# A three-stage decoder layer: x of later batches brought in as 32x32 blocks, the passage between the stages reordered, and the last output norm a tile later

## Chip, cores and metric

The kernel runs on one core of one Trainium2 chip. The metric is the device time of one execution in microseconds (us); lower is better.

## What is computed

A decoder layer on x of 4 batches x 512 positions x 512 features, in float32, with a context of 512 positions x 256 features: linear attention with a decay, cross-attention to the context, a gated feed-forward network, each followed by a residual and a layer norm. Cut to what matters:

```python
q, k, v = (silu(x @ W).reshape(b, n, 16, 32) for W in (Wq, Wk, Wv))
# chunks of 128 positions, per head, state S carried from chunk to chunk
scores = einsum('bchd,bshd->bhcs', q, k) * D          # D: decay within the chunk
o = einsum('bhcs,bshd->bchd', scores, v) + (q @ S) * q_decay
S = chunk_decay * S + einsum('bshd,bshe->bhde', k * k_decay, v)
o = group_rmsnorm(o * sigmoid((x @ Wg1) @ Wg2)) @ Wo  # norm per head
x1 = layernorm(x + o)
att = softmax((ctx @ Wq2.T + bq) @ (ctx @ Wk2.T + bk).T)   # 512 x 512, both sides from the context
x2 = layernorm(x1 + x1 @ att.T)
f = silu-gated product of x2 @ gate_w, x2 @ up_w;  y = layernorm(x2 + f @ down_w)
# gate_w, up_w, down_w are rounded to float8 first; two scales per column
```

## The kernel before, in words

Every float32 product is made of three TensorE matmuls on high and low parts (`hi*hi`, `lo*hi`, `hi*lo`). ScalarE makes the high part from the float32 value, another engine subtracts it to make the low part. Each engine runs a list of stages written by hand (`heads`, `outputs_and_values`, `last_batch`), and within one engine nothing overtakes. Nearly all transfers are issued by SyncE on one queue, in program order.

Phase 1 is the linear attention. Batch 0 starts alone. A loop then runs `heads(b, b+1)` and `outputs_and_values(b, b+1)` for b = 0, 1, 2; one turn takes 68.1 us in the trace, and the first begins near 40 us. `heads` goes over four groups g of four heads: scores on PE (L1411), `probs` on VectorE (L1556), next q and k projections (L1375), the state (L1431), `values` c = 0..3 on PE (L1340, L1345), `turned_back` (L1598) and `ot` (high part on ScalarE, `ot_lo` on VectorE, L1602), `q_decay` (L1212) and `norm_factors` (L1218, L1220) on GpSimd. The x of the next batch is loaded as four tiles of 128 positions (`load_x`, L1073) behind `scores(b, 1)`. In g = 2, PE turns these tiles against the identity (L1361, one group of four ahead of each `values`), ScalarE copies the result from PSUM as `xt_hi` (L1275), VectorE makes `xt_lo` from PSUM (L1542). In g = 3, `q(b+1, 0)` on PE reads them.

Beside that, the nine `prep` stages of a batch round the feed-forward weights of a third of the columns to float8: two VectorE operations on `magic` (L1533, L1536), then an add (L1195) and a subtract (L1201) on GpSimd.

The last batch is merged with the cross-attention of batch 0: the passage, `last_batch`, from about 240 us to 324 us. Its `("X", ...)` stages are those of phase 2: `weights`, `ctx`, `qk`, `en` (scores), `soft` (the softmax's scaling, VectorE L968 and L970), `x1t`, `at` (turns of the attention matrix), `xm` (attention times x1, L746), `x2t`, `squares` and `norms` (column norms of the rounded weights: squares on ScalarE L670 and GpSimd L616, sums by 96 PE matmuls of one column, L739), `scales`. `out` c (L1455) is the Wo product of tile c.

Phase 2 runs `pipeline_with_tails` for i = 0..3: twelve `inner_tile` stages f (gate and up matmuls L831; `th` on ScalarE, `tu` L1002 and `fu` L1007 on VectorE, `fu_lo` on GpSimd L631), four `down_tile` stages (L845, `stats3`, `norm3` L1016), and between them the cross-attention of batch i+1 in a fixed table, with `ct_lo` (L943) and the loads of x1 in 32x32 blocks (`x1b`, L562), which VectorE turns in place (L939). `tail(i-1)` ends the norm of the batch before (statistics of tile 3, norms of tiles 2 and 3). It is called in the list of stages of one batch:

```python
if f == 0 and i > 0:
    tail(i - 1)
```

## Time and profile before

| what | value |
|---|---|
| median of 3 runs | 651.21 us (651.06 to 651.35) |
| the profiled execution's own time | 651.26 us |
| its span in the trace | 649.5 us |
| TensorE busy | 620.2 us, 95% |
| GpSimd busy | 332.2 us, 51% |
| VectorE busy | 436.9 us, 67% |

The span runs from the first to the last instruction that the trace shows; 1.76 us of the profiled execution lie around it. A timeline's row gives start and length, then engine, line, operation, output and inputs, and a count where like instructions were joined. Square brackets name the idle time of that engine just before, and who ended it. In groups, the idle time of all members stands behind the second bar.

### The profile page before, as it was taken

What the parts mean: (1) busy time and instruction counts of PE and PEld (TensorE: products, weight loads), DVE (VectorE), ACT (ScalarE), POOL (GpSimd) and SP (SyncE); (2) the same over time, 40 slices, a digit from 0 to 9 for tenths busy, and PEclk for the clock granted to TensorE, in tenths of its full rate; (3) what the DMA queues carried; (4) which work ended last, traced back from release to release, by engine and by line L of the source; (5) the groups of instructions that cost most, each with busy time, mean ns of one, the idle gap of its engine ahead of it and who ended that gap; (6) DMA issues with size and microseconds to landing.
All of it is one profiled execution on the core that took longest, in us unless ns stands there. A gap on an engine that the chain in (4) does not pass through costs nothing.

```text
span 649.5 us, 11871 instructions
## 1 busy us (share of the span) xinstructions
PE 620.2 (95%) x4436; PEld 392.8 (60%) x4436; DVE 436.9 (67%) x780; ACT 211.4 (33%) x422; POOL 332.2 (51%) x337
## 2 busy tenths in 40 slices
PE   5999999999999999859999999999999899999996
PEld 3876787768767786637845565445654455544444
DVE  4758866886778777797877854578544786445424
ACT  6343331343134303445434511236111453113310
POOL 3169674868576957676452242542334421335333
PEclk9999999999999999998989999999999999999999
DMA  6603302321223133512261240120511000000001
GB/s 211 178 18 99 98 34 98 112 81 48 97 78 116 34 112 80 167 50 33 99 120 27 34 97 2 65 33 0 97 32 48 16 0 1 0 32 33 0 1 65
DMA packets 65247, 41.33 MB, mean 64 GB/s; under 512 B 46272, under 2 KB 49088, under 8 KB 65216
## 3 DMA queue, kind: packets, MB, share of 16 engines
q1 hardware_dynamic: 64016, 40.40, 22.4%
q10 hardware_dynamic: 1200, 0.53, 0.3%
q8 instruction: 18, 0.29, 0.2%
q14 instruction: 13, 0.11, 0.0%
HBM read 32.53 MB, written 8.39 MB: 63 GB/s over the span
## 4 chain that ended last, share of the span: by engine, by line
PE 87%; DVE 8%; ACT 1%; issue 1%; POOL 1%; DMA 1%; POOLq 0%; DVEq 0%; ACTq 0%
PE bank L831 22%; PE bank L1375 15%; PE bank L845 13%; PE bank L746 10%; PE bank L1386 7%; PE bank L1455 6%; PE bank L1340 3%; PE bank L1411 3%; PE bank L1345 2%; PE bank L761 2%; PE bank L1395 1%; PE bank L1421 1%; PE bank L1361 1%; PE bank L1438 1%; DMA wdn<-in_L_attn_Wq_dram 1%
## 5 line engine op out<-in xcount | busy, mean ns | idle before, releaser
L831 PE MATMUL bank<-x2t_hi,wgu 128*128 128x512 f16 x384 | 146.7, 382 | 2.4 <-DVE fu L1007 2.4
L831 PE MATMUL bank<-x2t_lo,wgu 128*128 128x512 f16 x384 | 146.5, 382 | 0.0
L631 POOL TENSOR_TENSOR fu_lo<-fu,fu_hi 128x512 f16<-128x512 f32 x48 | 56.2, 1171 | 129.6 <-ACT fu_hi L706 129.4
L845 PE MATMUL bank<-wdn,fu_hi 128*128 128x512 bf16 (+1 forms) x204 | 73.5, 367 | 0.0
L845 PE MATMUL bank<-wdn,fu_lo 128*128 128x512 bf16 (+1 forms) x204 | 73.5, 367 | 0.0
L712 ACT ACTIVATE th<-bank,tanh_scale 128x512 f32<-128x512 f32 x48 | 32.9, 686 | 120.7 <-PE bank L831 120.5
L831 PEld LDWEIGHTS bank<-x2t_hi,wgu 128*128 128x128 f16 x384 | 37.7, 98 | 51.0 <-issue 5.3
L1218 POOL TENSOR_TENSOR rs<-ss_e,neg_half 128x16 f32<-128x16 f32 x16 | 48.5, 3032 | 34.6 <-DVE ss_e L1593 34.6
L831 PEld LDWEIGHTS bank<-x2t_lo,wgu 128*128 128x128 f16 x384 | 37.8, 98 | 43.1 <-issue 1.1
L1195 POOL TENSOR_TENSOR raw<-raw,magic 128x512 f32<-128x512 f32 x36 | 51.1, 1418 | 16.8 <-DVE magic L1536 16.8
L1002 DVE SCALAR_TENSOR_TENSOR tu<-th,bank 128x512 f32<-128x512 f32 x48 | 32.7, 681 | 25.4 <-ACT th L712 25.4
L1007 DVE SCALAR_TENSOR_TENSOR fu<-bank,fuse_scale,tu 128x512 f32<-128x512 f32 x48 | 36.1, 751 | 11.0 <-PE bank L831 10.2
L1556 DVE TENSOR_TENSOR probs<-bank,decay 128x512 f32<-128x512 f32 x64 | 39.7, 682 | 4.0 <-PE bank L1411 4.0
L1045 DVE TENSOR_TENSOR y<-bank,down_b 128x512 f32<-128x512 f32 x15 | 10.4, 692 | 45.1 <-PE bank L845 45.1
L600 POOL TENSOR_TENSOR ve<-mv,eps_tile 128x1 f32<-128x1 f32 x32 | 9.8, 307 | 56.8 <-DVE mv L1024 40.9
L706 ACT ACTIVATE fu_hi<-fu 128x512 f16<-128x512 f32 x48 | 29.9, 623 | 10.8 <-DVE fu L1007 10.8
L845 PEld LDWEIGHTS bank<-wdn,fu_hi 128*128 128x128 f16 x204 | 20.0, 98 | 21.4 <-issue 0.8
L1201 POOL TENSOR_TENSOR wgu<-raw,magic 128x512 f32 (+1 forms) x24 | 30.9, 1288 | 3.8 <-POOL raw L1195 3.3
L845 PEld LDWEIGHTS bank<-wdn,fu_lo 128*128 128x128 f16 x204 | 20.0, 98 | 20.6
L1375 PE MATMUL bank<-xt_hi,wq_hi 128*128 128x512 f32 x64 | 27.4, 429 | 1.5 <-DVE xt_lo L1542 1.5
L746 PE MATMUL bank<-att_hi,x1t_hi 128*128 128x512 f32 x64 | 26.8, 418 | 1.3 <-DVE x1t_lo L948 1.0
L1602 DVE TENSOR_TENSOR ot_lo<-og,ot_hi 128x512 fp32r<-128x512 f32 x16 | 20.3, 1267 | 11.3 <-ACT ot_hi L1318 11.3
(197 smaller groups left out, 1408.5 us busy)
## 6 DMA issues: line engine op xcount, KB each, us to landing
xy<-in_x_dram SPq DMA_DIRECT2D x32, 256.0 KB, 4.2
x_scratch<-xy SPq DMA_DIRECT2D x16, 256.0 KB, 2.4
x1n<-x_scratch SPq DMA_DIRECT2D x16, 256.0 KB, 2.9
out_dram<-y SPq DMA_DIRECT2D x16, 256.0 KB, 2.0
raw<-in_L_ffn_gate_w_dram SPq DMA_DIRECT2D x12, 256.0 KB, 2.8
raw<-in_L_ffn_up_w_dram SPq DMA_DIRECT2D x12, 256.0 KB, 2.8
raw<-in_L_ffn_down_w_dram SPq DMA_DIRECT2D x12, 256.0 KB, 2.6
x1b<-x_scratch SPq DMA_DIRECT2D x48, 64.0 KB, 2.5
```

The lines of the kernel that those rows point to most:

```text
L631: nc.gpsimd.tensor_tensor(fu_lo[:, f, :], fu[:, f % 2, :], fu_hi[:, f, :], ALU.subtract).then_inc(flo_done, 1)
L712: nc.scalar.activation(th[:, f % 2, :], bank[f % 2][:], ACT.Tanh, scale=tanh_scale[:, f:f + 1]).then_inc(th_done, 1)
L746: mm = nc.tensor.matmul(out_, a(k), bb(k), start=(k == 0 and q == 0), stop=(k == len(ks) - 1 and q == 2))
L831: mm = nc.tensor.matmul(bank[first_bank + f % 2][:], wgu[:, w, k, f * P:(f + 1) * P], xt[:, k, :], start=(k + q == 0), stop=(k == K - 1 an ...
L845: mm = nc.tensor.matmul(bank[4 + t % 2 + h][:, cols], fa[:, f, t * P:(t + 1) * P], wdn[:, f, cols], start=(f + q == 0), stop=(f == FT - 1 ...
L1007: nc.vector.scalar_tensor_tensor(out=fu[:, f % 2, :], in0=bank[2 + f % 2][:], scalar=fuse_scale[:, f:f + 1], in1=tu[:, f % 2, :], op0=ALU. ...
L1195: nc.gpsimd.tensor_tensor(piece, piece, magic[:, r % 2, :], ALU.add).then_inc(raw_added, 1)
L1218: nc.gpsimd.tensor_tensor(rs[:, g, :], ss_e[:, g, :], neg_half[:], ALU.pow).then_inc(rs_ready, 1)
L1375: mm = nc.tensor.matmul(bank[n % 2][:], wt["w" + name][:, k, g * P:(g + 1) * P], xt[:, k, :], start=(k + i == 0), stop=(k == K - 1 and i = ...
L1386: mm = nc.tensor.matmul(bank[n % 2][:], xt[:, k, t * P:(t + 1) * P], wt["wv"][:, k, :], start=(k + i == 0), stop=(k == K - 1 and i == 2))
L1455: mm = nc.tensor.matmul(bank[6 + c % 2][:], ot[:, k, c * P:(c + 1) * P], wt["wo"][:, k, :], start=(k + i == 0), stop=(k == K - 1 and i == 2))
L1556: nc.vector.tensor_tensor(probs[:, :, j, :], bank[SC_BANK[j]][:].rearrange("p (c s) -> p c s", c=C), decay[:, g, j, :].unsqueeze(1).to_bro ...
```

## The change

**x of batches 1 to 3.** `load_x` gives way to `load_x_blocks`: 16 transfers of 64 KB, each with pieces of 32 floats, where there were four of 256 KB; the four waits for the stores of the tiles' last use stand ahead of all. VectorE turns the blocks in place, 512 columns at a time (`x_turn`, k = 0, 1 at the end of g = 1 and k = 2, 3 in g = 2). ScalarE copies `xt_hi` from SBUF, after the projection `k(b, 3)` and the turn; GpSimd makes `xt_lo`; PE has no turn and waits for `xt_done` for each k in `q(b+1, 0)`. The `prep` stages move within the batch.

**Last output norm.** `tail` has two parts: part 0, behind `inner_tile` 0, makes the statistics of tile 3 and the norm of tile 2; part 1, behind `inner_tile` 1, makes the norm of tile 3.

**The passage.** The cross-attention's weights are turned at g = 1 of the last batch. `ctx` stands a tile earlier, `qk` after `probs` of the last group, `prep` 6, 7 and 8 stand around `out` 0. `out_part` issues 9 of the 12 matmuls of `out` 0 and of `out` 1 (k = 0..2) ahead of the turns of the attention matrix, and `out` 0 and 1 keep three each. The scaling in `soft` goes from VectorE to ScalarE (in phase 2's loop too). ScalarE's squares wait for `prep` 5, or all of them, each for itself. `norms` stands ahead of `out` 3 and `scales` ahead of `stats` 3.

```diff
@@ heads, outputs_and_values
-                        st.append(("prep", b, (2, 5)[g // 2]))
+                        st.append(("prep", b, (2, 4)[g // 2]))
...
+                    if g == G - 2 and nb is not None:
+                        st += [("x_turn", nb, k) for k in range(2, K)]
...
-                    st += [("gated", b, g), ("k_turned",) + later, ("norm_factors", b, g), ("prep", b, (1, 3, 4, 6)[g])]
+                    st += [("gated", b, g), ("k_turned",) + later, ("norm_factors", b, g)]
+                    if g != 2:
+                        st.append(("prep", b, (1, 3, None, 5)[g]))
+                    if g == 1 and nb is not None:
+                        st += [("x_turn", nb, k) for k in range(2)]
@@ last_batch
-                    ("X", "x1t", 2, 3), ("X", "x1t_lo", 2, 3), ("prep", b, 7), ("turned_back", b, g), ("ot", b, g),
-                    ("X", "at", 0, 1), ("X", "at", 2, 3), ("prep", b, 8),
-                    ("out", b, 0), ("stats", b, 0), ("X", "squares", 0), ("X", "xm", 0),
+                    ("X", "x1t_lo", 0, 1), ("norm_factors", b, g), ("X", "en", 2, 3), ("out_part", b, 0),
+                    ("X", "soft", 2, 3), ("out_part", b, 1), ("X", "x1t", 2, 3), ("X", "x1t_lo", 2, 3),
+                    ("turned_back", b, g), ("ot", b, g),
+                    ("X", "at", 0, 1), ("X", "at", 2, 3), ("prep", b, 6),
+                    ("out", b, 0), ("stats", b, 0), ("prep", b, 7), ("X", "squares", 0), ("X", "xm", 0), ("prep", b, 8),
...
-                    ("out", b, 3), ("X", "x2t", 2, 3), ("stats", b, 3), ("norm", b, 2), ("X", "norms"), ("norm", b, 3),
-                    ("X", "scales")]
+                    ("out", b, 2), ("stats", b, 2), ("norm", b, 1), ("X", "x2t", 0, 1), ("X", "norms"),
+                    ("out", b, 3), ("X", "x2t", 2, 3), ("X", "scales"), ("stats", b, 3), ("norm", b, 2), ("norm", b, 3)]
@@ pipeline_with_tails and VectorE's tail
-                        if f == 0 and i > 0:
-                            tail(i - 1)
+                        if f < 2 and i > 0:
+                            tail(i - 1, f)
...
-                    norm3(i, C - 2)
-                    norm3(i, C - 1)
+                    norm3(i, C - 2 + part)
@@ ScalarE: softmax scaling, squares, xt_hi
-                        act.wait_ge(prep_done, 1 + B * PREP)
+                            act.wait_ge(prep_done, 1 + (B - 1) * PREP + 6 if n < SQ_RAW else 1 + B * PREP)
...
+                            nc.scalar.activation(att[:, m, :], att[:, m, :], ACT.Copy, scale=einv[:, m:m + 1]
+                                                 ).then_inc(att_done, 1)
...
+                            act.wait_ge(pa_ps, pa_result(b - 1, PA_USES - 1))
+                            act.wait_ge(x_turned, K * (b - 1) + t + 1)
+                            nc.scalar.activation(xt_hi[:, t, :], xyb[:, t, :], ACT.Copy).then_inc(xth_done, 1)
@@ SyncE
+                def load_x_blocks(b):
+                    for t in range(C):
+                        sp.wait_ge(x1_stored[t], 16 * b)
+                    for k in range(K):
+                        for q in range(J):
+                            sp.dma_start(xyb[q * HD:(q + 1) * HD, k, :].rearrange("s (r e) -> s r e", e=HD),
+                                         x_blocks[b, k, q]).then_inc(x_blocks_loaded[k], 16)
@@ GpSimd
+                        pool.wait_ge(xth_done, b * C + t + 1)
+                        nc.gpsimd.tensor_tensor(xt_lo[:, t, :], xyb[:, t, :], f32v(xt_hi[:, t, :]), ALU.subtract
+                                                ).then_inc(xt_done, 1)
@@ PE
+                            if name == "q" and g == 0 and not first_batch:
+                                pe.wait_ge(xt_done, xt_read(b, k))
...
+                        for k in range(K - 1):
+                            for i, (ot, wt) in enumerate(((ot_hi, w_hi), (ot_hi, w_lo), (ot_lo, w_hi))):
+                                nc.tensor.matmul(bank[6 + c % 2][:], ot[:, k, c * P:(c + 1) * P], wt["wo"][:, k, :],
+                                                 start=(k + i == 0), stop=False)
@@ VectorE
-                            nc.vector.tensor_scalar(att[:, m, :], att[:, m, :], einv[:, m:m + 1], None, ALU.mult
-                                                    ).then_inc(xp_done, 1)
+                    elif name == "x_turn":
+                        k = a[0]
+                        dve.wait_ge(x_blocks_loaded[k], 16 * J * b)
+                        nc.vector.transpose(xyb[:, k, :], xyb[:, k, :]).then_inc(x_turned, 1)
```

The loop's GpSimd order from group g = 1's norm factors to those of g = 2, before (`raw` and `wgu` are a `prep`, `qd` the decay of q, `rs` and `ogt` the norm factors; register rows belong to the loop):

```order
L1218 TENSOR_TENSOR rs<-ss_e,neg_half 128x16
L1220 TENSOR_TENSOR ogt<-ogt,rs 128x512
L1193 REGISTER_ALU
L1195 TENSOR_TENSOR raw<-raw,magic 128x512
L1201 ISA
L1201 TENSOR_TENSOR wgu<-raw,magic 128x512
L1208 REGISTER_ALU
L1211 REGISTER_ALU
L1212 TENSOR_TENSOR qd<-qf,qdec 128x384
L1217 REGISTER_ALU
L1218 TENSOR_TENSOR rs<-ss_e,neg_half 128x16
L1220 TENSOR_TENSOR ogt<-ogt,rs 128x512
```

And the rows of the changed kernel from the same `qd` on:

```order
L1237 TENSOR_TENSOR qd<-qf,qdec 128x384
L1224 ISA
L1225 TENSOR_TENSOR xt_lo<-xy,xt_hi 128x512
L1224 REGISTER_ALU
L1225 TENSOR_TENSOR xt_lo<-xy,xt_hi 128x512
L1224 REGISTER_ALU
L1225 TENSOR_TENSOR xt_lo<-xy,xt_hi 128x512
L1224 REGISTER_ALU
L1225 TENSOR_TENSOR xt_lo<-xy,xt_hi 128x512
L1242 REGISTER_ALU
L1243 TENSOR_TENSOR rs<-ss_e,neg_half 128x16
L1245 TENSOR_TENSOR ogt<-ogt,rs 128x512
```

Four subtractions of 128x512 now stand between `qd` and the norm factors of g = 2.

VectorE's order from the end of the FFN of one batch into the start of the next (phase 2, i = 1 to 3), before (L1022 and L1024 are the statistics of the last output tile, L1016 the output norms, `tu` and `fu` those of `inner_tile` 1 and 2, then `cn` the context's turns):

```order
L1022 BN_STATS bst<-y 128x6
L1024 BN_AGGR mv<-bst 128x2
L1016 TENSOR_SCALAR y<-y,mv,rstd 128x512 x2
L1002 SCALAR_TENSOR_TENSOR tu<-th,bank 128x512
L1007 SCALAR_TENSOR_TENSOR fu<-bank,fuse_scale,tu 128x512
L935 STREAM_TRANSPOSE cn<-cn 128x512 x2
L1002 SCALAR_TENSOR_TENSOR tu<-th,bank 128x512
L1007 SCALAR_TENSOR_TENSOR fu<-bank,fuse_scale,tu 128x512
L943 TENSOR_TENSOR ct_lo<-cn,ct_hi 128x512 x2
```

The same stretch of the changed kernel:

```order
L1038 BN_STATS bst<-y 128x6
L1040 BN_AGGR mv<-bst 128x2
L1032 TENSOR_SCALAR y<-y,mv,rstd 128x512
L1018 SCALAR_TENSOR_TENSOR tu<-th,bank 128x512
L1023 SCALAR_TENSOR_TENSOR fu<-bank,fuse_scale,tu 128x512
L1032 TENSOR_SCALAR y<-y,mv,rstd 128x512
L954 STREAM_TRANSPOSE cn<-cn 128x512 x2
L1018 SCALAR_TENSOR_TENSOR tu<-th,bank 128x512
L1023 SCALAR_TENSOR_TENSOR fu<-bank,fuse_scale,tu 128x512
```

The second of the two norms now stands behind the first `tu` and `fu`.

TensorE at the end of the passage, before (L761 are the turns of `x2`, L1455 the last matmuls of `out` 3, L739 the column sums, L831 the first gate matmul; the last three rows of the fence begin phase 2):

```order
L1455 MATMUL bank<-wo_hi,ot_hi 128x512
L1455 MATMUL bank<-wo_lo,ot_hi 128x512
L1455 MATMUL bank<-wo_hi,ot_lo 128x512
L761 MATMUL bank<-ident,x2n 128x128 x8
L739 MATMUL bank<-ones,fu_hi 128x1 x48
L739 MATMUL bank<-ones,fu_lo 128x1 x48
L500 UNCONDITIONAL_BRANCH
L500 ISA
L827 ISA
L831 MATMUL bank<-x2t_hi,wgu 128x512
```

In the changed kernel, from the turns of the first two tiles to the first three matmuls of `out` 3:

```order
L1500 MATMUL bank<-wo_hi,ot_lo 128x512
L780 MATMUL bank<-ident,x2n 128x128 x8
L758 MATMUL bank<-ones,fu_hi 128x1 x48
L758 MATMUL bank<-ones,fu_lo 128x1 x48
L1500 MATMUL bank<-wo_hi,ot_hi 128x512
L1500 MATMUL bank<-wo_lo,ot_hi 128x512
L1500 MATMUL bank<-wo_hi,ot_lo 128x512
```

The column sums moved ahead of `out` 3, so that nothing stands between the turns of the last two tiles and the FFN.

## Rows read from the trace of the kernel before

**Rows 1.** page, part 1: busy time, share of the span, instructions of each engine

```profile
PE 620.2 (95%) x4436; PEld 392.8 (60%) x4436; DVE 436.9 (67%) x780; ACT 211.4 (33%) x422; POOL 332.2 (51%) x337
```

**Rows 2.** windows: stretch, length; busy PE, PEld, DVE, ACT, POOL; clock, DMA

```profile
60.00:150.00 90.00, 89.87 (x923) 65.32 (x922) 69.32 (x123) 29.36 (x64) 65.09 (x50) 1.00 0.25 80
...
275.00:310.00 35.00, 27.30 (x215) 20.40 (x214) 30.68 (x61) 18.15 (x38) 25.58 (x22) 0.90 0.21 47
```

**Rows 3.** TensorE's timeline (start, length, line, operands, count) in batch 0

```profile
61.50 0.60 PE L1361 MATMUL bank<-ident,xy 128*128 128x128 f32 x4
...
68.22 0.50 PE L1375 MATMUL bank<-xt_hi,wq_hi 128*128 128x512 f32 x1
...
70.39 0.39 PE L1375 MATMUL bank<-xt_hi,wq_hi 128*128 128x512 f32 x1
```

**Rows 4.** TensorE's groups by line in 60 to 72 us

```profile
L1361 PE MATMUL bank<-ident,xy 128*128 128x128 f32 x16 | 2.5, 277 | 0.1
```

**Rows 5.** SyncE's issues near 54 us

```profile
54.25 1.92 SPq L1073 DMA_DIRECT2D xy<-in_x_dram  x4
```

**Rows 6.** tile `x1b`: us or ns min/median/max, first to last start

```profile
L562 SPq DMA_DIRECT2D x1b<-x_scratch x48: 312/488/1717, 322.2 to 461.7; - x48
L939 DVE STREAM_TRANSPOSE x1b<-x1b x12: 698/702/707, 352.1 to 537.3; 128x512 f32<-128x512 f32 x12
...
DMA to landing us min/median/max: 2.0/2.5/4.6
```

**Rows 7.** VectorE's timeline in batch 0

```profile
53.59 1.37 DVE L1602 TENSOR_TENSOR ot_lo<-og,ot_hi 128x512 fp32r<-128x512 f32 x1 [0.70 <-ACT ot_hi L1318]
...
58.94 2.48 DVE L1556 TENSOR_TENSOR probs<-bank,decay 128x512 f32<-128x512 f32 x4
```

**Rows 8.** GpSimd's timeline in batch 0; brackets: idle before, and who ended it

```profile
54.36 1.72 POOL L1195 TENSOR_TENSOR raw<-raw,magic 128x512 f32<-128x512 f32 x1
...
62.42 1.29 POOL L1195 TENSOR_TENSOR raw<-raw,magic 128x512 f32<-128x512 f32 x1
...
65.12 1.00 POOL L1212 TENSOR_TENSOR qd<-qf,qdec 128x384 f32<-128x384 f32 x1
70.89 3.05 POOL L1218 TENSOR_TENSOR rs<-ss_e,neg_half 128x16 f32<-128x16 f32 x1 [4.76 <-DVE ss_e L1593]
```

**Rows 9.** GpSimd's groups by line and form, whole span

```profile
L1195 POOL TENSOR_TENSOR raw<-raw,magic 128x512 f32<-128x512 f32 x36 | 51.1, 1418 | 16.8 <-DVE magic L1536 16.8
...
L1220 POOL TENSOR_TENSOR ogt<-ogt,rs 128x512 f32<-128x512 f32 x16 | 16.8, 1049 | 1.3
...
L1187 POOL TENSOR_TENSOR wo_lo<-wgu,wo_hi 128x512 fp32r<-128x512 f32 x4 | 5.0, 1288 | 6.0 <-ACT wo_hi L1270 6.0
```

**Rows 10.** TensorE's groups by form, whole span

```profile
L831 PE MATMUL bank<-x2t_hi,wgu 128*128 128x512 f16 x384 | 146.7, 382 | 2.4 <-DVE fu L1007 2.4
...
L746 PE MATMUL bank<-ct_hi,xw_hi 128*128 128x512 f32 x16 | 6.7, 421 | 4.3 <-DVE ct_lo L943 2.9 <-DVE ct_lo L892 1.4
```

**Rows 11.** VectorE's timeline at the start of the FFN of batch 1

```profile
417.52 1.25 DVE L1016 TENSOR_SCALAR y<-y,mv,rstd 128x512 f32<-128x512 f32 x1 [2.87 <-POOL rstd L603]
```

**Rows 12.** TensorE's timeline at the end of the passage

```profile
320.48 1.03 PE L761 MATMUL bank<-ident,x2n 128*128 128x128 f32 x8
...
323.75 0.38 PE L831 MATMUL bank<-x2t_hi,wgu 128*128 128x512 f16 x1
```

**Rows 13.** GpSimd's timeline in the passage

```profile
302.28 1.30 POOL L1201 TENSOR_TENSOR wdn<-raw,magic 128x512 bf16<-128x512 f32 x1
...
304.33 1.04 POOL L616 TENSOR_TENSOR fu_hi<-wgu 128x512 bf16<-128x512 f16 x1
```

**Rows 14.** ScalarE's timeline in the passage

```profile
303.67 4.28 ACT L670 ACTIVATE fu_hi<-wgu 128x512 bf16<-128x512 f16 x8 [4.80 <-POOL wdn L1201]
```

**Rows 15.** VectorE's timeline at the end of the passage

```profile
321.74 1.29 DVE L894 SCALAR_TENSOR_TENSOR x2t_lo<-bank,x2t_hi 128x512 f16<-128x512 f32 x2 [0.23 <-ACT x2t_hi L652]
```

**Rows 16.** windows of TensorE alone: busy, granted clock

```profile
325.00:328.00 3.00, 3.00 (x9) 0.50 1.01 115
```

More of the change, by code:

```diff
@@ L63 @@
 PA_USES = C + C + 2 * G
+PA_LATER = C + 2 * G
 B5_USES = 1 + 3 * G
@@ L187, in build @@
             wv_hi_done, wv_lo_done = sem("wv_hi_done"), sem("wv_lo_done")
+            x_blocks_loaded = [sem(f"x_blocks{k}_loaded") for k in range(K)]
+            x_turned = sem("x_turned")
             x_loaded = [sem(f"x{t}_loaded") for t in range(C)]
@@ L299, in last_batch @@
                 st = heads(b, None)
[L300 to L311 removed]
+                weights = st.index(("k", b, g - 1)) + 1
@@ new lines, in last_batch @@
+                loads = st.index(("k", b, g)) + 1
+                ctx = st.index(("values", b, g - 1, 1))
+                return [("X", "first loads")] + st[:weights] + [("X", "weights")] + st[weights:loads] + [
+                    ("X", "loads")] + st[loads:ctx] + [("X", "ctx")] + st[ctx:] + [
+                    ("scores", b, g), ("probs", b, g), ("X", "qk"), ("state", b, g), ("prep", b, 4),
+                    ("values", b, g, 0), ("values", b, g, 1), ("gate", b, g), ("X", "en", 0, 1),
+                    ("turned_back", b, g - 1), ("ot", b, g - 1), ("prep", b, 5),
+                    ("values", b, g, 2), ("values", b, g, 3), ("X", "soft", 0, 1), ("X", "x1t", 0, 1), ("gated", b, g),
+                    ("X", "x1t_lo", 0, 1), ("norm_factors", b, g), ("X", "en", 2, 3), ("out_part", b, 0),
[3 more added lines that the diff above has]
+                    ("out", b, 0), ("stats", b, 0), ("prep", b, 7), ("X", "squares", 0), ("X", "xm", 0), ("prep", b, 8),
@@ L416, in build @@
             SQ_ACT = 4
+            SQ_RAW = FT - 1
             def share(first, end, quarter):
@@ L641, in down_tile, with tail @@
                         rstd_op(mv3, ve3, rstd3, t, mv3_ready, ve3_ready, rstd3_ready, n)
-                def tail(i):
+                def tail(i, part):
+                    if part == 1:
+                        return
                     rstd_op(mv3, ve3, rstd3, C - 1, mv3_ready, ve3_ready, rstd3_ready, (i + 1) * C)
@@ L1127, in stage @@
                         if not isinstance(b, int):
-                            for t in range(C):
-                                load_x(b + 1, t)
+                            load_x_blocks(b + 1)
                         else:
@@ L1441, in stage @@
                         pe.wait_ge(wqk_lo_done, 4)
+                    elif name == "out_part":
+                        c = a[0]
+                        pe.wait_ge(wlo_done, 2 + K)
+                        pe.wait_ge(ot_done, b * G + G - 1)
+                        pe.wait_ge(probs_done, 1 + J * G * (b + 1))
+                        for k in range(K - 1):
+                            for i, (ot, wt) in enumerate(((ot_hi, w_hi), (ot_hi, w_lo), (ot_lo, w_hi))):
+                                nc.tensor.matmul(bank[6 + c % 2][:], ot[:, k, c * P:(c + 1) * P], wt["wo"][:, k, :],
+                                                 start=(k + i == 0), stop=False)
+                    elif name == "out" and isinstance(b, int) and b == B - 1 and a[0] < 2:
+                        c = a[0]
+                        pe.wait_ge(ot_done, b * G + G)
+                        for i, (ot, wt) in enumerate(((ot_hi, w_hi), (ot_hi, w_lo), (ot_lo, w_hi))):
+                            mm = nc.tensor.matmul(bank[6 + c % 2][:], ot[:, K - 1, c * P:(c + 1) * P], wt["wo"][:, K - 1, :],
+                                                  start=False, stop=(i == 2))
+                        mm.then_inc(wo_ps, 1)
                     elif name == "out":
```

78 lines of the change are left out of this document (37 added, 41 removed).

## Prediction

> **What bounds the kernel now.** The page's busy times come first: TensorE is busy 95% of the span, no other engine much over two thirds [rows 1]. An average can't say what an edit is worth, so the windows come next. In the loop over batches TensorE is busy 89.87 of 90 us; in 275 to 310 us, the passage, only 27.30 of 35, with VectorE at 30.68 and GpSimd at 25.58 [rows 2]. So in the loop a matmul taken away shortens the run, unless the engine that takes over its work makes TensorE wait. In the passage matmuls may be had for nothing, and the chain through VectorE, ScalarE and GpSimd sets the end. In the FFN the groups by form show which waits of TensorE remain: 2.4 us for `fu` and 2.9 us for `ct_lo` L943 [rows 10]. The change touches all three stages. I cost each against the profiled execution, 651.26 us, which stands 0.05 us above the median of the runs.
>
> **Loop, what goes.** Per batch TensorE loses 16 turns, 2.5 us busy, back to back with other matmuls [rows 4]. From the first turn at 61.50 to the projection q(b+1, 0) at 68.22 lie 6.72 us [rows 3]; without the turns 4.2 us.
>
> **Loop, what comes.** (a) SyncE issues 16 block transfers instead of 4. Those of before take 1.92 us from 54.25 [rows 5]. The nearest transfer of the new form is `x1b`, 64 KB with pieces of equal size: 488 ns an issue, 2.5 us to landing [rows 6]. The eighth, the last of k = 1, is issued by 54.25 + 8 x 0.49 = 58.2 and lands near 60.6. (b) VectorE's turns of k = 0 and 1 stand ahead of `probs` of g = 2, which began at 58.94 and took 2.48 [rows 7]. A turn is 0.70 us [rows 6]; the second ends near 61.3, `probs` then runs to 63.8. Values need the first quarters first and begin near 63.3, not 61.5: q could start at 63.3 + 4.2 = 67.5, still 0.7 earlier than before. Queued behind those turns on VectorE are `probs`, the state and `ot`; TensorE waits for the first of these. (c) The low parts decide. GpSimd makes four, behind `qd`, which ends at 65.12 + 1.00 = 66.12, in the hole of 4.76 us that it had there [rows 8]. The nearest row is `wo_lo`, the same subtraction of an f32r high part at the same size: 5.0 us for four, 1.26 each [rows 9]. They end at 67.4, 68.6, 69.9, 71.15. TensorE takes k = 0 at 67.5 without delay, but k = 3, whose first matmul began at 70.39 [rows 3], now begins after 71.15: 0.8 us late. (d) VectorE's `ot_lo` runs beside them. Where an addition of GpSimd ran beside an `ot_lo` (53.59 to 54.96 [rows 7]) it took 1.72, against 1.29 for the same instruction at 62.42 [rows 8]: 0.43 more. That puts k = 3 at 71.6, 1.2 us late. I take 1.2 x 3 = **+3.6 us**, since an `ot_lo` stands in that place each batch. Bounds: operations of 1.05 us, as `ogt` of the same size [rows 9], end at 70.3, no loss, 0; operations of 1.72 each end at 73.0, 2.6 late, +7.8. A gain in this term would need them under 1.05, which no row shows. The 2.5 us of turns thus come back as a wait for `xt_lo`. Moving the `prep` stages costs nothing: they leave that place, and `rs`, which began at 70.89, begins some 0.5 us later, under g = 3.
>
> On that lengthening the Trainium skill, "SBUF — State Buffer", section "SBUF: two separate sides", states more: VectorE and GpSimd share a port pair as an exclusive lock, held for a whole instruction, where both inputs of VectorE's operation lie in SBUF, and the other engine fully blocks. The trace agrees that the neighbour slows; its one pair shows 0.43 us, since that addition started inside the other. What a full wait would make of the time is a rival below.
>
> **FFN.** Norm 3 of the last tile waits 2.87 us for `rstd` on GpSimd, runs 1.25, and holds `tu` and `fu` of tile 1 [rows 11], for which TensorE idles 2.4 us in all, 0.8 at the start of each of three batches; the late `fu` also pushes the context's turns and `ct_lo`, 2.9 us in two batches [rows 10]. Part 1 behind `inner_tile` 1 puts norm and wait behind `fu`. The norm is then late for nothing but the output's store. The rest of VectorE's list there is unchanged. I take both waits: **-5.3 us**. Bounds: -2.4 (only `fu`; the norm still stands ahead of `ct_lo`) and -5.3. The softmax's scaling, moved to ScalarE in the loop, is covered: ScalarE is busy a third of the span [rows 1], and `at` stands three tiles, 10 us, later; without that cover each of four would cost 0.6.
>
> **Passage.** Of `out` 0 and 1, 9 of 12 matmuls each are issued into idle time. Nine matmuls of this kind take 2.17 us (68.22 to 70.39 [rows 3]); those of `out` 0 filled idle time already, those of `out` 1 stood in the closed row of `xm`, so TensorE reaches `out` 2 up to 2.2 us sooner. What is late next: the column norms, now ahead of `out` 3, need the squares, and those need `prep` 8, whose last operation ended at 303.58 and which released ScalarE's squares at 303.67 [rows 13, 14]. In the new order `prep` 6 stands behind the turns of the attention matrix, 7 behind `out` 0, 8 behind `xm` 0; raw 8 can't load before 6 frees its buffer, and on GpSimd three preps (two operations of 1.30 each) share the queue with five pairs of variance and `rstd` (one lay between 303.58 and 304.33, 0.8) and four squares of 1.04 [rows 13]. I add that chain from about 300.5: 7.8 + 5 x 0.8 + 4 x 1.04 = 16.0, so the norms can be summed from 316.5 to 318. Turns and norms took 3.3 from 320.48 [rows 12], the norms alone some 2.4; they end at 319 to 320.4, then `out` 3, 12 x 0.24 = 2.9, then the turns of x2 and `x2t_lo`, which before ended 2.5 after the turns began, under the norms (321.74 + 1.29 [rows 15]), and are now bare. FFN starts at 324.3 to 325.7, where it started at 323.75 [rows 12]. Against that, behind the norms the granted clock stood at 0.50, its lower level of 1.2 GHz, from 325 to 328 while the first FFN matmuls ran [rows 16]; that drop now falls on `out` 3, which is shorter than the drop; I set a saving of 0.7. Net **+0.5 us**, bounds -2.5 (norms not late: the whole 2.2 and a little clock kept) and +5 (preps each wait for their load, 2.5 us).
>
> **Sum.** 651.26 + 3.6 - 5.3 + 0.5 = **650.1 us** (A).
>
> **Rivals.**
> B, the low parts are not late: operations near 1.05 us, or room ahead of them. Loop 0: 651.26 - 5.3 + 0.5 = **646.5**. For it: `ogt` [rows 9]; against it: `wo_lo`, the same operation, at 1.26.
> C, slower: GpSimd's four subtractions in g = 2 cost more than FFN and passage return. It decides from (5.3 - 0.5) / 3 = 1.6 us per batch, a chain that ends at 72.0, a mean of 1.47 us each. The additions L1195 have a mean of 1.418, not far off [rows 9]. If one of the four waits out a whole `ot_lo` (1.37 [rows 7]), the chain ends at 72.5, 2.1 late: 651.26 + 6.3 - 5.3 + 0.5 = **652.8**; at 1.72 each, +7.8, **654.3**. Against it: in rows 8 only one addition is stretched. The full wait is what the Trainium skill, "SBUF — State Buffer", section "SBUF: two separate sides", would give.
> D, the whole 2.5 us is saved in each batch: 651.26 - 7.5 - 5.3 + 0.5 = **639.0**. It needs the chain to end near 68, which only an earlier start of GpSimd could give; `qd` speaks against it.
> E, the passage's GpSimd chain is longer than added: +5 in place of +0.5, **654.6**, for it the idle of VectorE and the load of raw 8 behind `prep` 6.
> F, the change doesn't do what it says in the FFN: `ct_lo` stays late behind the moved norm and only `fu` is saved: 651.26 + 3.6 - 2.4 + 0.5 = **653.0**.
>
> **How the numbers follow.** A 0.40, B 0.22, C 0.16, D 0.05, E 0.10, F 0.07. A measurement of this kernel can tell 0.2%, 1.3 us, from no change, so faster means below 649.9. A's own range, 647.5 to 652.5, straddles it: 0.19 faster, 0.15 same, 0.06 slower. B and D are faster, C, E and F mostly slower, 0.05 of them same. Faster 0.46, same 0.20, slower 0.34. The range from 645.5 to 655.0 leaves out D, and the far ends of B, C and E: 0.85 inside.
>
> **What would show each step.** Loop: no L1361 rows past batch 0; TensorE's wait for `xt_lo` on GpSimd in q(b+1, 0), at k = 3, about 1.2 us, and four `xt_lo` near 1.3 us. If that wait is 0, B; if over 1.6, C. If instead `values` waits for `probs` beyond 63.3, the block loads are late. FFN: `fu` and `ct_lo` L943 gone from TensorE's waits; F if `ct_lo` stays. Passage: the norms waiting for squares of GpSimd or ScalarE behind `prep` 8, a bare `x2t_lo` ahead of the FFN, and the half clock in `out` 3. The prediction is wrong as a whole if the loop's period, 68.1 us, falls by over 1 us, or rises by over 2.

## The result, and the profile after

The changed kernel takes 658.13 us (median of 6 runs, 655.78 to 659.79) against 650.27 us for the kernel before (6 runs): a ratio of 1.012, 95% interval 1.0101 to 1.0139. It is 7.9 us slower, 3 us beyond the upper end of the range. The profiled execution has a span of 657.9 us, 8.4 more than before; it is the longest of the six (659.79 us), 1.7 above their median, so what its trace gives is nearer the upper end of what the change costs.

Where these 8.4 us lie is read from the starts of one instruction that every batch has: the state's matmuls of group 0 (the mark, below), on TensorE's timeline before, then after. After, they stand 71.0 us apart, then 71.3 and 71.3 (of the four, the first and the last are shown), where a turn of the loop took 68.1.

```profile
37.09 0.40 PE L1431 MATMUL bank<-v,kn 128*32 128x32 f32 x24
...
241.40 0.40 PE L1431 MATMUL bank<-v,kn 128*32 128x32 f32 x24
```

```profile
36.50 0.40 PE L1460 MATMUL bank<-v,kn 128*32 128x32 f32 x24
...
250.10 0.40 PE L1460 MATMUL bank<-v,kn 128*32 128x32 f32 x24
```

From the last of them to the first gate matmul of the FFN (250.10 to 336.10, below) lie 86.0 us; before, 82.35 (241.40 to 323.75 [rows 12]). From that gate matmul to the end: 321.8, before 325.75. So the loop lost 9.3 us, the passage 3.65, phase 2 gained 3.95, and the start of phase 1 was 0.6 shorter: 8.4 in all. All three stages differ from the forecast (+3.6, +0.5, -5.3), the loop most.

**Loop.** The scores ahead of q(b+1, 0) before; then, after, TensorE's timeline around the place of [rows 3] and its windows (stretch, length, busy with count, granted clock, DMA share, GB/s):

```profile
67.12 1.17 PE L1411 MATMUL bank<-qf,kf 32*128 32x128 f32 x32
```

```profile
62.89 0.43 PE L1370 MATMUL bank<-probs,v 128*32 128x128 f32 x8 [1.83 <-DVE probs L1607]
...
68.20 2.09 PE L1440 MATMUL bank<-qf,kf 32*128 32x128 f32 x32
70.22 0.80 PE L1404 MATMUL bank<-xt_hi,wq_hi 128*128 128x512 f32 x1
...
72.75 0.40 PE L1404 MATMUL bank<-xt_hi,wq_hi 128*128 128x512 f32 x1
```

```profile
55.00:61.00 6.00, 6.00 (x48) 1.00 0.80 131
64.00:71.00 7.00, 7.00 (x78) 0.51 0.46 147
71.00:74.00 3.00, 3.00 (x37) 1.00 0.63 175
```

The four turns are gone, and in their place stands an idle time of 1.83 us, ended by `probs`. Behind it the granted clock is at 0.51, the lower level, for 7 us: the scores at 68.20 take 2.09 us where the same group took 1.17, and q starts at 70.22, not near 67 (the forecast's 67.5, less the 0.6 by which everything here stands earlier). The matmuls for k = 3 begin at 72.75. VectorE shows why `probs` is late, GpSimd that the low parts are not the cause:

```profile
59.76 0.71 DVE L1586 STREAM_TRANSPOSE xy<-xy 128x512 f32<-128x512 f32 x1 [0.71 <-DMA xy<-in_x_dram]
60.39 2.45 DVE L1607 TENSOR_TENSOR probs<-bank,decay 128x512 f32<-128x512 f32 x4
```

```profile
65.48 5.41 POOL L1225 TENSOR_TENSOR xt_lo<-xy,xt_hi 128x512 fp32r<-128x512 f32 x4
```

The turn of k = 1 waited 0.71 us for its blocks; `probs` ended at 62.84. The four low parts end at 70.89, as forecast (71.15 to 71.6, less 0.6), before TensorE, at the lower clock, asks for them.

**Phase 2.** TensorE's groups by form: the waits for `fu` and for `ct_lo` of [rows 10] are gone, but there is a new one of 3.4 us for `x1t_lo`, 2.48 of it at one place, ahead of the cross-attention of batch 1, where 0.61 stood before (at 368.15).

```profile
L850 PE MATMUL bank<-x2t_hi,wgu 128*128 128x512 f16 x384 | 145.7, 379 | 1.7 <-DVE x2t_lo L913 1.7
...
L765 PE MATMUL bank<-att_hi,x1t_hi 128*128 128x512 f32 x64 | 28.3, 442 | 4.2 <-DVE x1t_lo L967 3.4 <-DVE att_lo L911 0.7
```

```profile
380.71 0.49 PE L765 MATMUL bank<-att_hi,x1t_hi 128*128 128x512 f32 x1 [2.48 <-DVE x1t_lo L967]
```

**Passage.** After, TensorE's timeline and its windows; then a window of the kernel before. The attention product `xm` 0 (L765, 309.01) and the matmuls ahead of it run at 0.50; so does `out` 3 behind the norms; then 1.65 us pass until `x2t_lo` is there. Before, the clock was down too, but elsewhere: for 6.8 us ahead of `xm` 0, in a stretch with idle time, and at the start of the FFN [rows 16].

```profile
309.01 0.80 PE L765 MATMUL bank<-att_hi,x1t_hi 128*128 128x512 f32 x1 [0.74 <-DVE att_lo L911]
...
328.97 0.48 PE L1500 MATMUL bank<-wo_hi,ot_hi 128*128 128x512 f32 x1
...
333.02 1.43 PE L780 MATMUL bank<-ident,x2n 128*128 128x128 f32 x8
336.10 0.39 PE L850 MATMUL bank<-x2t_hi,wgu 128*128 128x512 f16 x1 [1.65 <-DVE x2t_lo L913]
```

```profile
307.00:313.00 6.00, 5.25 (x12) 0.50 0.00 0
331.00:333.00 2.00, 2.00 (x6) 0.50 0.90 304
```

```profile
291.00:297.00 6.00, 3.95 (x18) 0.50 0.73 131
```

### The profile page after: what moved, and what is told of

It is laid out like the page before. It is cut to its first block, busy times and chain, and to the rows that moved or that the text cites. A ratio compares the mean times of both kernels' runs of the same rounds, so it can differ in the third digit from the quotient of the medians.

```text
span 657.9 us, 11898 instructions
## 1 busy us (share of the span) xinstructions
PE 624.7 (95%) x4377; PEld 395.2 (60%) x4388; DVE 420.0 (64%) x764; ACT 219.5 (33%) x438; POOL 345.4 (52%) x349
## 4 chain that ended last, share of the span: by engine, by line
PE 81%; DVE 8%; POOL 3%; DMA 2%; issue 2%; ACT 2%; SPq 2%; POOLq 0%; DVEq 0%; ACTq 0%
PE bank L850 24%; PE bank L864 13%; PE bank L765 11%; PE bank L1404 9%; PE bank L1415 7%; PE bank L1500 6%; PE bank L1370 2%; PE bank L1375 2%; PE bank L780 2%; PE bank L1440 2%; DVE probs L1607 1%; POOL rs L1243 1%; SPq L1091 1%; PE bank L1424 1%; DMA xy<-in_x_dram 1%
## 5 line engine op out<-in xcount | busy, mean ns | idle before, releaser
L864 PE MATMUL bank<-wdn,fu_hi 128*128 128x512 bf16 (+1 forms) x193 | 69.3, 366 | 0.0
L1215 POOL TENSOR_TENSOR raw<-raw,magic 128x512 f32<-128x512 f32 x36 | 48.3, 1341 | 26.1 <-DVE magic L1581 26.1
L1370 PE MATMUL bank<-probs,v 128*32 128x128 f32 x512 | 26.4, 295 | 9.5 <-DVE probs L1607 7.3
L765 PE MATMUL bank<-att_hi,x1t_hi 128*128 128x512 f32 x64 | 28.3, 442 | 4.2 <-DVE x1t_lo L967 3.4
```

Source lines behind the costliest of these rows:

```text
L765: mm = nc.tensor.matmul(out_, a(k), bb(k), start=(k == 0 and q == 0), stop=(k == len(ks) - 1 and q == 2))
L864: mm = nc.tensor.matmul(bank[4 + t % 2 + h][:, cols], fa[:, f, t * P:(t + 1) * P], wdn[:, f, cols], start=(f + q == 0), stop=(f == FT - 1 ...
L1215: nc.gpsimd.tensor_tensor(piece, piece, magic[:, r % 2, :], ALU.add).then_inc(raw_added, 1)
L1370: mm = nc.tensor.matmul(bank[4][j * HD:(j + 1) * HD, span], v[:, c, cols], probs[:, c, j, :], start=(c == 0), stop=(c == 0), skip_group_ch ...
```

## Experiments

The table gives each kernel's median and its ratio to the kernel before, which was timed again beside it (649.7 to 651.6 us). "Period" is a turn of the loop in the trace, "passage" the stretch defined above, both in us.

| kernel | median | ratio, 95% interval | periods | passage |
|---|---|---|---|---|
| before | 650.3 | 1 | 68.1 (three times) | 82.35 |
| changed | 658.1 | 1.0101 to 1.0139 | 71.0, 71.3, 71.3 | 86.0 |
| norm alone | 645.1 | 0.9895 to 0.9943 | 68.1 | 82.4 |
| blocks of x alone | 656.4 | 1.0081 to 1.0130 | 71.1, 69.7, 69.3 | 82.35 |
| passage alone | 657.8 | 1.0100 to 1.0143 | 68.1 | 86.35 |
| changed, hole filled | 654.5 | 1.0034 to 1.0097 | 69.36 (three times) | 86.3 |
| changed, turns late | 655.6 | 1.0045 to 1.0098 | 69.3, 69.3, 70.0 | 87.9 |
| passage alone, norms back | 655.2 | 1.0054 to 1.0098 | 68.1 | 83.4 |
| passage alone, scaling back | 655.5 | 1.0060 to 1.0122 | 68.1 | 86.7 |
| passage alone, both back | 655.3 | 1.0039 to 1.0090 | 68.1 | 86.6 |
| passage alone, norms back, filled | 655.3 | 1.0055 to 1.0107 | 68.1 | 83.65 |
| norm and blocks, better placed | 642.8 | 0.9844 to 0.9923 | 69.35, 66.9, 66.9 | 82.4 |
| the same, earlier loads | 639.5 | 0.9799 to 0.9840 | 66.6 (three times) | 82.5 |
| the same, with a mended passage | 641.3 | 0.9831 to 0.9895 | 66.6 | 82.7 |

**The three parts, one at a time.** The norm alone is the hunks of `tail`; the blocks alone have the loop's new `prep` places; the passage alone has `last_batch`, the squares' waits and the scaling on ScalarE.

> The kernel before with only the last output norm a tile later. Theory (the norm held VectorE's list, so TensorE waited 2.4 us for fu and 2.9 us for ct_lo): both waits go, 5.3 us less than before. Rival (the norm, still ahead of ct_lo, only shifts that wait): 2.4 us less. Rival (something else is late next): no change.

> The kernel before with only the blocks of x, their turns on VectorE, the low parts on GpSimd and the prep stages of the loop as the change has them. In the trace after, the loop grew by 9.3 us over three batches. Theory (the two turns of x ahead of probs in group 2 leave TensorE idle for 1.8 to 2.1 us, and it then runs at its lower clock until q): 9 us slower than before, with the granted clock at 0.50 behind the idle time. Rival (only the late low parts of GpSimd cost, as was forecast): 3.6 us slower, clock at 1.00. Rival (the loop's growth came from another part of the change): no change.

> The kernel before with only the passage rebuilt and the softmax's scaling on ScalarE. In the trace after, the passage grew by 3.7 us, and phase 2 gained 4.0 where the two waits are worth 5.3. Theory (the parts add up: 3.7 in the passage, 1.3 in phase 2 by later x1 blocks): 5 us slower than before. Rival (the passage is long only because the preps come to it late from the changed loop): 0 to 1 us slower.

By medians they give -5.1, +6.3 and +7.6, together +8.8 where the whole has +7.9: the parts nearly add up. The norm's theory holds in full. The passage alone costs more than the 5 of its theory, and its rival falls: the passage is as long with the loop unchanged. The blocks' +6.3 lies between theory (9) and rival (3.6), and the trace says why, since the three batches differ. TensorE's timeline (the wait for `probs` in group 2 of each batch, and one of the last batch's waits for `xt_lo`), and windows behind those waits:

```profile
62.78 1.10 PE L1364 MATMUL bank<-probs,v 128*32 128x128 f32 x12 [2.26 <-DVE probs L1583]
...
133.69 0.43 PE L1364 MATMUL bank<-probs,v 128*32 128x128 f32 x8 [2.08 <-DVE probs L1583]
...
202.94 0.43 PE L1364 MATMUL bank<-probs,v 128*32 128x128 f32 x8 [1.62 <-DVE probs L1583]
...
211.25 0.50 PE L1396 MATMUL bank<-xt_hi,wq_hi 128*128 128x512 f32 x1 [0.27 <-POOL xt_lo L1219]
```

```profile
63.00:69.00 6.00, 5.99 (x68) 0.50 0.62 160
135.00:137.00 2.00, 2.00 (x25) 0.50 0.34 119
202.00:212.00 10.00, 8.21 (x104) 1.00 0.53 140
```

The first batch has the lower clock for some 7 us and a period of 71.1; the second for some 3.5 us, 69.7; the third has the full clock after an idle time of 1.62, and 69.34. That last is 1.24 above 68.1: the forecast's 1.2, with the low parts of GpSimd in TensorE's waits, the last of them at k = 3, where it put them. Theory and rival are both in one trace, and the clock is the difference.

**The hole filled.** In the changed kernel:

```diff
                 def values(b, g, c):
+                    if c == 0 and g == G - 2 and not isinstance(b, int):
+                        pe.wait_ge(qkv_done, qkv_read(b, pa_use("q", g + 1)))
+                        for n in range(8):
+                            nc.tensor.matmul(bank[pa_use("q", g + 1) % 2][:], w_hi["wq"][:, 0, 0:P], w_hi["wk"][:, 0, :],
+                                             start=True, stop=True)
```

> The changed kernel with eight more matmuls of 128x512 (results not used) between k(b, 3) and the first values of group 2, in the hole where TensorE waits for probs. Theory (the lower clock behind that hole costs more than the hole): the granted clock stays at 1.00 from there to q, each batch gets 1.5 to 2.5 us shorter, the run 5 to 7 us shorter than the changed kernel, so 1 to 3 us slower than the kernel before. Rival (the clock falls for another reason, or the low parts of x set q's end anyway): within 1 us of the changed kernel, 7 to 9 us slower than before.

By the medians it is 3.6 us shorter than the changed kernel, below the 5 to 7 that theory named and 4.3 slower than before instead of 1 to 3, but outside the rival. Work that computes nothing made the kernel faster. TensorE's window and its last wait in batch 0:

```profile
64.00:71.00 7.00, 6.49 (x97) 1.00 0.61 148
```

```profile
71.64 0.50 PE L1409 MATMUL bank<-xt_hi,wq_hi 128*128 128x512 f32 x1 [0.28 <-POOL xt_lo L1225]
```

The clock stays at 1.00, and the period is 69.36 in all three batches, 1.26 above before. Waits for `xt_lo` are left; k = 3 begins at 71.64, 34.5 us after the mark of that batch (37.13), as it does in the third batch of the blocks alone (211.25 less 176.76), where it stood 33.3 after it before. GpSimd's chain sets that start, filled hole or not. So in these two executions, of the loop's 9.3 us, 3.8 are the low parts (3 x 1.26, forecast 3.6) and 5.5 the lower clock. The medians differ by less, 3.6: the changed kernel's profiled execution is its longest, and the filled one's start and passage were 0.9 longer.

**The turns behind `probs`.**

```diff
                     st += [("q_decay",) + later, ("state", b, g)]
+                    if g == 2 and nb is not None:
+                        st += [("x_turn", nb, k) for k in range(2)]
...
-                    if g == 1 and nb is not None:
-                        st += [("x_turn", nb, k) for k in range(2)]
```

> The changed kernel with one move: the turns of x for k = 0, 1 stand behind probs and the state of group 2, no longer ahead of them. Theory (those turns hold probs, TensorE idles 1.8 to 2.1 us, and the lower clock behind it costs 1.6 to 2 more per batch; the low parts of GpSimd cost 1.2): the wait for probs in group 2 goes, the loop's period falls from 71.2 to about 69.4 us, and the run is 3 to 6 us shorter than the changed kernel, 2 to 5 us slower than before. Rival (moved behind, the turns make the low parts later, and TensorE idles in q instead, long enough for the lower clock): period 70 to 71.5, within 3 us of the changed kernel.

The wait for `probs` is gone and the period falls to 69.34 in two batches, as theory has it: the turns' place was the cause of the hole. The rival shows too: in every batch TensorE now waits for the low parts instead (1.8 to 2.35 us in all), and in the third the clock falls behind that (a wait and a window there):

```profile
206.53 0.50 PE L1404 MATMUL bank<-xt_hi,wq_hi 128*128 128x512 f32 x1 [1.52 <-POOL xt_lo L1225]
```

```profile
209.00:211.00 2.00, 1.98 (x5) 0.50 0.82 195
```

By the medians the run is 2.6 us shorter than the changed kernel, less than theory's 3 to 6. In the profiled executions the loop won 4.9 us, of which 1.9 went again in the passage, which took 87.9; between 652.2 and 659.2 it is the least steady kernel here.

**Inside the passage.** First the norms at their old place, the scaling on VectorE, and both:

> The rebuilt passage alone, with norms and scales back at their old places behind out 3 and the last turns. Theory (ahead of out 3 the norms leave x2t_lo bare, 1.65 us of idle time, and put the lower clock under out 3): 1.5 to 3 us shorter than the rebuilt passage alone, so 4.5 to 6 us slower than before. Rival (the place of the norms is indifferent, the time went in the first half of the passage): no difference from the rebuilt passage, 7.5 us slower than before.

> The rebuilt passage alone, with the softmax's scaling left on VectorE. Theory (on ScalarE it delays the high parts of x1, for which VectorE and then TensorE wait, 2.5 us and a lower clock in batch 1's cross-attention, 0.5 in the later ones): 3 us shorter than the rebuilt passage alone, about 4.5 us slower than before. Rival (that wait is there because the x1 blocks come later while TensorE comes earlier): the wait for x1t_lo stays at 2.5 us, within 1 us of the rebuilt passage alone. Rival (VectorE is the longer queue in the passage, as the change has it): slower than the rebuilt passage alone.

> The rebuilt passage alone, with the norms at their old place and the softmax's scaling on VectorE. Theory (these two parts make most of its loss, and add up: 2.1 and 3.0 us by their traces, of 7.6): 2 to 3 us slower than before, what is left being the first half of the passage (TensorE's idle times ahead of xm 0 and the lower clock under it). Rival (the parts don't add, since one exposes the other): 4 to 6 us slower. Rival (the rest of the new order is worth its 2 us of filled idle time): as fast as before or faster.

With the scaling on ScalarE the norms' place is worth 2.9 us of the passage (86.35 to 83.4; 2.1 of the span); with the scaling on VectorE it is worth nothing there (86.7 and 86.6). The scaling cost 3.9 in phase 2 (span less FFN start: 655.6 - 327.60 = 328.0 alone, 652.6 - 328.50 = 324.1 with it back); with the norms back it cost 2.7 (328.2 against 325.55), since there the clock stayed up behind the wait ahead of the cross-attention of batch 1. That wait says how. TensorE in the passage alone, then with the scaling back; then ScalarE and VectorE in the passage alone:

```profile
372.19 0.79 PE L755 MATMUL bank<-att_hi,x1t_hi 128*128 128x512 f32 x1 [2.48 <-DVE x1t_lo L957]
```

```profile
371.23 0.50 PE L750 MATMUL bank<-att_hi,x1t_hi 128*128 128x512 f32 x1 [0.61 <-DVE x1t_lo L952]
```

```profile
359.80 1.33 ACT L703 ACTIVATE att<-att,einv 128x512 f32<-128x512 f32 x2
361.02 0.62 ACT L683 ACTIVATE x1t_hi<-x1b 128x512 fp32r<-128x512 f32 x1
```

```profile
361.67 0.69 DVE L957 TENSOR_TENSOR x1t_lo<-x1b,x1t_hi 128x512 fp32r<-128x512 f32 x1 [0.96 <-ACT x1t_hi L683]
```

On ScalarE the scaling stands ahead of the high parts of x1 in the same queue, and VectorE waits for the first of these. Both theories hold for their part in the traces; by the medians the norms gave 2.6 us (theory 1.5 to 3), the scaling 2.2 (theory 3). With both back the kernel is still 0.65% slower than before, some 4 us, not 2 to 3: the parts don't add up, as the rival of that run has it. With the scaling on VectorE, `xm` 0 comes 60.5 and 62.3 us after the last mark, with it on ScalarE 59.4 and 59.0 (before: 58.7): in the passage the move helps, in phase 2 it harms.

What might be left of the passage's loss then is the lower clock under `xm`. With the norms back, the window shows it, and the idle times ahead of `xm` 0 were filled in the next kernel:

```profile
301.00:304.00 3.00, 3.00 (x7) 0.50 0.00 0
```

```diff
+                def keep_busy(n):
+                    pe.wait_ge(og_done, 1 + B * G)
+                    for _ in range(n):
+                        nc.tensor.matmul(bank[4][:], w_hi["wo"][:, 0, 0:P], w_hi["wo"][:, 1, :], start=True, stop=True)
...
+                        if first_x(b):
+                            keep_busy(4 if st[1] == 2 else 0)
...
+                        for _ in range(5 * (c == 0)):
+                            nc.tensor.matmul(bank[4][:], w_hi["wo"][:, 0, 0:P], w_hi["wo"][:, 1, :], start=True, stop=True)
...
+                            if first_x(b):
+                                keep_busy(4)
```

> The rebuilt passage alone with the norms at their old place, and 13 more matmuls of 128x512 (results not used) in TensorE's three idle times ahead of xm 0: 4 ahead of the second turns of the attention matrix, 5 ahead of out 0, 4 ahead of xm 0. Theory (those idle times bring the lower clock, under which xm 0 then runs for some 6 us): the granted clock stays at 1.00 through xm, the passage gets 2.5 to 3.5 us shorter than with the norms back alone, so 2 to 3 us slower than before. Rival (the clock falls for something else, such as the turns): the clock is at 0.50 there still, within 1 us of the norms back alone, 5 to 6 us slower than before.

The first half of theory holds, the second falls: the clock is full from 282 to 322, and the time is the same. TensorE's windows and waits; then VectorE there, and in the kernel before:

```profile
282.00:322.00 40.00, 37.24 (x284) 1.00 0.18 42
325.00:329.00 4.00, 4.00 (x11) 0.50 0.85 172
```

```profile
315.74 0.66 PE L776 MATMUL bank<-ident,x2n 128*128 128x128 f32 x4 [0.72 <-DVE x2n L925]
...
324.10 0.60 PE L850 MATMUL bank<-x2t_hi,wgu 128*128 128x512 f16 x1 [1.70 <-DVE x2t_lo L913]
```

```profile
301.95 1.52 DVE L1569 TENSOR_SCALAR magic<-raw 128x512 uint32<-128x512 uint32 x1
...
306.27 0.99 DVE L1569 TENSOR_SCALAR magic<-raw 128x512 uint32<-128x512 uint32 x1 [0.75 <-DMA raw<-in_L_ffn_down_w_dram]
```

```profile
308.74 0.69 DVE L983 TENSOR_TENSOR x2n<-bank,x1n 128x512 f32<-128x512 f32 x1 [0.69 <-PE bank L746]
```

TensorE now comes sooner to waits that were covered: 0.72 for `x2n`, 1.70 for `x2t_lo`, and the lower clock returns at the start of the FFN. From `xm` on, VectorE's chain through the second layer norm sets the end of the passage here; TensorE's filled idle time did not shorten it. The rows show what made that chain longer: `prep` 7 and 8, which the change puts among the tiles of `xm`, bring two more pairs of `magic` operations, 4.1 us with 0.75 of waiting for a load, where VectorE waited for TensorE before. The last norm of `x2n` ends 78.5 us after the last mark instead of 76.3. No run moved these two `prep` stages alone, so that they are the whole cause is not shown.

**A version that beats both.** Norm and blocks without the rebuilt passage; turns behind `probs`; `prep` 3 behind the norm factors of group 2; then the loads a group earlier:

```diff
@@ against the blocks of x alone; the turns as in the diff above
-                    if g != 2 or nb is None:
-                        st.append(("prep", b, (1, 3, 4, 5)[g]))
+                    r = ((1, 3, 4, 5) if nb is None else (1, None, 3, 5))[g]
+                    if r is not None:
+                        st.append(("prep", b, r))
@@ the second kernel only
+                    elif name == "scores" and a[0] == 0 and not isinstance(b, int):
+                        load_x_blocks(b + 1)
                     elif name == "scores" and a[0] == 1:
-                        if not isinstance(b, int):
-                            load_x_blocks(b + 1)
-                        else:
+                        if isinstance(b, int):
```

> The kernel before with the norm a tile later and the blocks of x, without the rebuilt passage; the turns for k = 0, 1 behind probs and the state of group 2, and prep 3 behind the norm factors of group 2 instead of group 1, so that GpSimd comes to the low parts 2.6 us sooner. Theory (probs, the lower clock and the late low parts were all that kept the 2.5 us of turns from being saved): a period of 65.6 to 66.5 us, 5 to 7 us less in the loop, 5 in the FFN, so 10 to 12 us faster than before. Rival (something else takes the time in the loop): a period of 68, 5 us faster than before.

> The norm a tile later and the blocks of x as in the kernel with turns behind probs and prep 3 behind group 2's norm factors, with the block loads issued behind the scores of group 0 instead of group 1. Theory (in batch 0 two block turns waited 1.1 and 1.5 us for their transfers, then TensorE for xt_lo and kn, and the clock fell; period 69.35 against 66.88 in the other batches): batch 0 gets a period of 66.9 too, 2.4 us less, about 10 us faster than before. Rival (batch 0 is longer for another reason): no change, 7 us faster than before.

> The norm a tile later, the blocks of x with turns behind probs, prep 3 behind group 2's norm factors and loads behind the scores of group 0, and the rebuilt passage with the norms back, those 13 matmuls, and the scaling on ScalarE for the first batch alone. Theory (the rebuilt passage loses by the lower clock, the norms' place and the scaling in the later batches, and gains 1 to 2 us without them): 1 to 2 us less than the kernel without the rebuilt passage, a ratio of 0.979 to 0.981. Rival (the rebuilt passage has no gain of its own): as that kernel or slower, 0.982 to 0.987.

The first gives 1.2% (ratio 0.9884), some 7 us and not the 10 to 12 of its theory, with two of three batches at 66.9; the second, with all three at 66.6, gives 639.5 us, a ratio of 0.982: 1.8% faster than before and about 19 us faster than the change. Not all of the second step is the loop: its profiled execution also has phase 2 shorter by 1.7 us (317.8 against 319.5), since the start of the FFN, at 0.50 in the first (323 to 326), ran at 1.00 (320 to 324). The blocks of x then save 1.5 us per batch of the 2.5 that the turns took. TensorE's last wait there in batch 0, and the window around it:

```profile
69.32 0.50 PE L1399 MATMUL bank<-xt_hi,wq_hi 128*128 128x512 f32 x1 [0.28 <-POOL xt_lo L1222]
```

```profile
55.00:72.00 17.00, 16.72 (x214) 1.00 0.37 105
```

The passage mended on top (norms back, filled, scaling on ScalarE in the first batch alone) adds nothing, 641.3: the rival of that run. In its trace the loop and the passage are as they were without it (66.6; 82.7 against 82.5), and phase 2 is 2.4 us longer, with the lower clock back over the start of the FFN (317.6 to 324.4).

## Why the prediction was wrong, by its own steps

**Loop, step (b): the step that failed.** The prediction counted the 1.8 us by which `values` comes later against the 2.5 of turns, and went on at full clock: q at 63.3 + 4.2 = 67.5. The idle time came out as worked out (1.83), q did not: 70.22, since the matmuls between ran at the lower level. The rows for it were on the table: [rows 2] has 0.90 over a stretch with idle time and 1.00 over one without, [rows 16] 0.50 behind the column sums. The prediction used the latter for the passage, but put the clock behind a hole that it made itself at nothing. The fill run prices it at 5.5 us of 9.3 (3.6 by the medians of all runs). That the hole's length came out to the tenth has some luck in it: the first values wait for all four quarters of `probs` (the code waits for J more `probs_done`), not for the first as the prediction read it, and `probs` ended 0.4 earlier than forecast.

**Loop, steps (c) and (d): right.** Low parts of 1.26 each, one stretched by 0.43, 1.2 us late per batch; measured 1.24 and 1.26 where the turns stood as in the change and the clock was full. The stretch is in the tile's durations (min, median, max in ns), after:

```profile
L1225 POOL TENSOR_TENSOR xt_lo<-xy,xt_hi x12: 1267/1278/1728, 65.5 to 211.9; 128x512 fp32r<-128x512 f32 x12
```

1.73 against a median of 1.28. The long rival, a wait as long as `ot_lo`, did not come. The rows of batch 0 (GpSimd's first and second `xt_lo`, VectorE's `ot_lo`):

```profile
65.48 1.27 POOL L1225 TENSOR_TENSOR xt_lo<-xy,xt_hi 128x512 fp32r<-128x512 f32 x1
66.71 1.72 POOL L1225 TENSOR_TENSOR xt_lo<-xy,xt_hi 128x512 fp32r<-128x512 f32 x1
```

```profile
66.29 1.01 DVE L1653 TENSOR_TENSOR ot_lo<-og,ot_hi 128x512 fp32r<-128x512 f32 x1 [0.98 <-ACT ot_hi L1348]
```

The subtraction during which `ot_lo` begins keeps its 1.27; `ot_lo` ends 0.55 behind it; the next one takes 0.45 more. In all nine such places (changed kernel, filled, blocks alone) `ot_lo` ends 0.54 to 0.55 us behind that subtraction, whether its row is 1.01 or 1.64 us long, and the next is 0.43 to 0.47 longer. So the length of `ot_lo`'s row holds its own wait, and rival C's price, 1.37, took that length for what GpSimd would lose. The Trainium skill ("SBUF — State Buffer", section "SBUF: two separate sides") has an exclusive lock that whichever starts first holds for its whole instruction while the other fully blocks; the trace agrees, with each of the two held in turn. Rival C was slower for the wrong mechanism: its 654 had GpSimd late, and in the changed kernel, at the lower clock, GpSimd was not.

**FFN: right, but a cover was taken for granted.** The waits for `fu` and `ct_lo`: 5.3 forecast, 5.1 by the run with the norm alone. The scaling on ScalarE was costed at nothing, "covered: ScalarE is busy a third of the span". A share of the span is no cover: what stands behind the scaling in ScalarE's list are the high parts of x1, which VectorE and then TensorE wait for. It cost 2.7 to 3.9 in phase 2, the more where the lower clock followed.

**Passage: GpSimd's chain right, the rest mis-sized.** The norms could be summed from 316.5 to 318; in the passage alone, where the loop is as before, they started at 317.66 and waited 0.28 us for GpSimd's squares:

```profile
318.38 1.05 PE L748 MATMUL bank<-ones,fu_hi 128*128 128x1 bf16 x36 [0.28 <-POOL fu_hi L620]
...
327.60 0.39 PE L840 MATMUL bank<-x2t_hi,wgu 128*128 128x512 f16 x1 [1.65 <-DVE x2t_lo L903]
```

The bare `x2t_lo` came as forecast (1.65). FFN started at 327.60, 1.9 after the forecast's end. The mis-sized term is the clock again: under the drop behind the norms `out` 3 took 4.4 us there (4.05 in the changed kernel, 328.97 to 333.02) and not 2.9. The start of the FFN, at full clock now, gets it back: 1.7 in phase 2 of the passage alone with the scaling back (324.1 against 325.8 before), so "a saving of 0.7" was about nothing. `out` 2 was to come up to 2.2 sooner by the nine matmuls; it began 72.8 us after the last mark, before 72.7, since `xm` 0 began 0.7 later and, at the lower level, took 1.4 more. And the two `magic` operations of each moved `prep` stood nowhere in the sum, which followed GpSimd alone: with the norms back, VectorE's chain, longer by them, is what the FFN waits for.

**Rivals and range.** No rival had the place that decided. C and E ended on the right side, at 654, with other mechanisms; the range was too narrow since the loop's new idle time counted as its own length. The sign named for the whole, a period that rises by over 2, came: 2.9 to 3.2.

**Open.** Why the clock falls behind one idle time and not behind its like (below). The passage with the turns late took 1.9 more with new waits for `x2n` (0.70) and for the squares (0.75) and with `out` 3 at 5.3 us instead of 4.05, the lower clock lasting 6.8 us there instead of 3.4; why that lasted longer is open too.

## What to carry to other kernels

A hole that an edit opens in TensorE's work is priced with the stretch behind it: look at the windows for what the granted clock did behind holes of like length, and let one bound of the range run that stretch at the lower level. A stage that is moved is counted on every engine that it uses, not on the one that seemed to decide. Before an engine's work is moved behind "it has time", read which instructions stand behind it in its own list and who waits for those. And where several engines are close to the bound, a part that frees one of them shows its worth only when tried alone.
